# A gated two-layer block on one core: another order in the first attention, two shared chunks placed ahead of the expert tiles, plain loads for two blocks' routed rows

**Trace summary.** How to read it: one execution, slowest core, us unless ns; L and a number is a source line. 1 busy time by engine, 2 the same in 40 slices (tenths; PEclk the granted TensorE clock), 3 DMA queues, 4 the chain that set the end, 5 groups by cost and what they waited for, 6 DMA issues and landing times.

```text
span 543.5 us, 8316 instructions
## 1 busy us (share of the span) xinstructions
PE 476.3 (88%) x2688; PEld 372.5 (69%) x2688; DVE 295.9 (54%) x660; ACT 235.6 (43%) x473; POOL 180.6 (33%) x214
## 2 busy tenths in 40 slices
PE   0687789969996999999999869998799999999995
PEld 0454567757874677777778657777588878788784
DVE  2577978474333244344335589998853444544232
ACT  0254346323331444544432479988833233323322
POOL 1545304016663145345335566873200000000000
PEclk9988779998999899999999989999999999999998
DMA  7992035542223233433218702100000000010011
GB/s 277 348 300 60 1 81 131 127 90 89 91 93 119 60 120 107 144 120 109 88 59 149 145 18 59 30 2 2 1 1 0 1 12 29 0 39 1 0 40 39
DMA packets 35126, 43.18 MB, mean 79 GB/s; under 512 B 10800, under 2 KB 29104, under 8 KB 34960
## 3 DMA queue, kind: packets, MB, share of 16 engines
q1 hardware_dynamic: 30112, 27.30, 17.7%
q0 software_dynamic: 4272, 13.01, 8.7%
q10 hardware_dynamic: 704, 2.38, 1.2%
HBM read 26.05 MB, written 16.63 MB: 79 GB/s over the span
## 4 chain that ended last, share of the span: by engine, by line
PE 61%; DVE 13%; issue 9%; POOL 7%; ACT 6%; DMA 2%; SPq 0%; DVEq 0%; ACTq 0%; POOLq 0%
PE wide L850 8%; PE wide L403 7%; PE wide L405 7%; PE wide L404 7%; POOL slots_x L2054 6%; PE bank L660 4%; PE bank L403 3%; PE bank L405 3%; PE bank L404 3%; PE bank L872 3%; PE bank L873 3%; PE bank L682 2%; DMA x_sb<-in_x 1%; ACT c_e L1164 1%; PE wide L834 1%
## 5 line engine op out<-in xcount | busy, mean ns | idle before, releaser
L2061 POOL DMA_INDIRECT rows_y<-y_e,target x39 | 37.5, 962 | 67.8 <-ACT y_e L1264 66.9
L1415 DVE TENSOR_TENSOR h_sb<-s_sb,wide 128x512 f32<-128x512 f32 x32 | 22.0, 688 | 68.7 <-PE wide L405 53.8
L850 PE MATMUL wide<-wx,xe 128*128 x156 | 54.8, 475 | 1.1 <-ACT xe L1251 1.1
L1023 ACT ACTIVATE s_sb<-wide 128x512 f32<-128x512 f32 x32 | 19.1, 598 | 79.9 <-PE wide L405 79.9
L403 PE MATMUL wide<-f_xt,w_hi 128*128 128x512 f32 (+1 forms) x128 | 51.3, 401 | 0.5 <-DVE f_xt L1364 0.5
L405 PE MATMUL wide<-f_xt,w_lo 128*128 128x512 f32 (+1 forms) x128 | 50.0, 390 | 0.0
L404 PE MATMUL wide<-f_xt,w_hi 128*128 128x512 f32 (+1 forms) x128 | 49.8, 389 | 0.0
L2054 POOL DMA_INDIRECT slots_x<-xn,slot x32 | 31.8, 992 | 45.8 <-DVE slot L1752 27.8
L403 PE MATMUL wide<-xt,ws_hi 128*128 128x512 f32 x88 | 36.4, 413 | 2.9 <-DVE s_sb L1679 2.9
L850 PEld LDWEIGHTS wide<-wx,xe 128*128 128x128 f32 x156 | 30.0, 196 | 12.8 <-issue 3.3
L1226 ACT ACTIVATE s_sb<-wide 128x512 f32<-128x512 f32 x24 | 14.3, 597 | 49.4 <-PE wide L405 41.7
(11 more groups left out here) (238 smaller groups left out, 1206.4 us busy)
## 6 DMA issues: line engine op xcount, KB each, us to landing
slots_x<-fill SPq DMA_DIRECT2D x1, 5070.0 KB, 24.0
x_in<-slots_x SPq DMA_DIRECT2D x19, 260.0 KB, 2.8
stage<-in_ffn_w SPq DMA_DIRECT2D x8, 384.0 KB, 3.5
stage<-in_moe_w SPq DMA_DIRECT2D x6, 384.0 KB, 7.3
x_sb<-rows_y POOLq DMA_DIRECT2D x4, 512.0 KB, 9.5
x_sb<-rows_y POOLq DMA_DIRECT2D x2, 768.0 KB, 8.1
wx<-in_moe_w SPq DMA_DIRECT2D x10, 128.0 KB, 2.4
ctxv<-in_ctx_v ACTq DMA_DIRECT2D x1, 1024.0 KB, 8.1
```

The source lines that it names most:

```text
L850: mm = pe.matmul(bank[i % 2][:, 0:GU], xe[:, i % 3, kk * P:(kk + 1) * P], wx[:, bass.ds(at_expert[i] + kk * GU, GU)], start=kk == 0, stop= ...
L1023: act.activation(s_sb[:, c % 2, :], bank[c % 2][:, :], ACT.Silu).then_inc(done(p + "silu"), 1)
L1415: dve.tensor_tensor(h_sb[:, c % 2, :], s_sb[:, c % 2, :], bank[2 + c % 2][:, :], ALU.mult) .then_inc(done(p + "t"), 1)
L2061: pool.indirect_dma_start(out=rows_y, out_offset=bass.IndirectOffsetOnAxis(ap=target[:, i:i + 1], axis=0), in_=y_e[:, i % 4, :], in_offset ...
```

**Timings so far.**

- median of 3 runs: 545.55 us (544.24 to 548.22)
- the profiled execution: 545.21 us, span 543.5 us
- TensorE (PE) busy: 476.3 us, 88% of the span
- VectorE (DVE) busy: 295.9 us, 54%
- ScalarE (ACT) busy: 235.6 us, 43%
- GpSimd (POOL) busy: 180.6 us, 33%
- chain that ended last, by engine: PE 61%, DVE 13%, issue 9%, POOL 7%, ACT 6%

**Reference program.**

```python
x = x + tanh(g_xattn[0]) * mha16(layernorm(x), ctx, ctx, causal)   # 64 context tokens, masked by position
h = layernorm(x)
p = softmax(h @ Wr); weights, chosen = top_k(p, 2)                 # 8 experts, hidden 176 each
moe = sum_k weights[k] * swiglu(h, Wg, Wu, Wd)[chosen[k]]
shared = sigmoid(h @ Wsg) * swiglu(h, Sg, Su, Sd)                  # hidden 704
x = x + tanh(g_ffn[0]) * (moe + shared)
x = x + tanh(g_xattn[1]) * attention(layernorm(x), ctx)            # projections, RMS norms, 16 heads
x = x + tanh(g_ffn[1]) * swiglu(layernorm(x), w_gate, w_up, w_down)   # hidden 1024
```

**Patch.** In the first attention all four engines get another order. In TensorE's list the scores of group i + 1 stand ahead of the probabilities' turn of group i, and that turn and the product with the values are in the same pass of the loop, not one pass later. The values of the second attention are copied out by ScalarE, half by half, into a tile set to zero at the start, where VectorE multiplied them by a mask; means go to bank 3 and turned outputs to bank 5. The low parts of shared chunks 1 and 3 are made by GpSimd, not VectorE, and GpSimd makes the masked keys two groups ahead in two buffers. The router's exponentials stand ahead of `high(3)` and `silu(4)` in ScalarE's list. Gate and up of chunks 18 and 19 stand ahead of the tiles. Blocks 0 and 1 both take their routed rows by the plain load; the turn and the projection of block 0 stand later in TensorE's list, and block 1 is made ready before block 0's bias. In the first step of the second attention the shared additions follow the second `shift`.

```diff
-        a_kb = sb("a_kb", [P, 2, 2, 256], F32, ra)
+        a_kb = sb("a_kb", [P, 2, 2, 2, 256], F32, ra)
...
-        PARTS = ((1, 4), (4, 6), (6, 8))
+        PARTS = ((2, 4), (4, 6), (6, 8))
...
-                sp.dma_start(y_0[:, k], tokens_y[:, 0:2, k]).then_inc(done("y_0"), 16)
+                sp.dma_start(y_0[:, k], tokens_y[:, 0:4, k]).then_inc(done("y_0"), 16)
...
             turn_a(0)
-            for i in range(NG + 1):
...
+            scores_a(0)
+            keys_a(0)
+            values_a(0, 0)
+            values_a(0, 1)
+            for i in range(NG):
+                more = i + 1 < NG
+                if more:
+                    turn_a(i + 1)
+                    values_a(i + 1, 0)
+                    scores_a(i + 1)
+                keys_turn(i)
+                if more:
+                    keys_a(i + 1)
+                p_turn_a(i)
+                if more:
+                    values_a(i + 1, 1)
+                else:
                     rows_turn(0, 0, bank[4])
...
+                    rows_turn(0, 1, bank[6])
+                pv_a(i)
+                o_turn_a(i)
...
             gate(17)
             down(15)
+            gate(18)
+            up(18)
             down(16)
+            gate(19)
+            up(19)
             down(17)
...
-            gate(18)
+            gate(20)
             unit_turn(FIT - 1)
-            up(18)
+            up(20)
             expert_out(FIT - 1)
 
 
-            gate(19)
-            up(19)
             shared_tail(NG - 2, 0, bank[7])
-            gate(20)
-            up(20)
             down(18)
...
             gate(22)
             up(22)
+            down(20)
+            gate(23)
+            down(21)
             pe.wait_ge(done("b_x"), 4 * (NG - 1))
             x_turn(0, bank[7])
-            down(20)
-            gate(23)
+            down(22)
             q_proj(0, bank[7])
-            down(21)
+            down(23)
             q_turn(0, bank[7])
-            down(22)
-            down(23)
...
+            for i in range(NG):
+                more = i + 1 < NG
+                if more:
+                    q_out(i + 1)
+                    scores_out(i + 1)
+                wait(act, done("a_sub"), i + 1)
+                act.activation(a_s[:, i % 2, :], a_s[:, i % 2, :], ACT.Exp, scale=SCALE).then_inc(done("a_exp"), 1)
...
+                p_out_a(i)
+                if more:
+                    values_out(i + 1)
+                    act_split0(act, i + 1)
...
+                means_out(i)
...
+            router_exp()
             high(3)
             silu(4)
-            router_exp()
...
+            for i in range(NG):
+                dve.wait_ge(done("a_msk"), 2 * (i + 1))
+                dve.tensor_reduce(a_mx[:], by_head(a_s[:, i % 2, :], NH), AX.X, ALU.max).then_inc(done("a_mx"), 1)
                 if i == 0:
...
+                    norm_a(1)
+                shift_a(i)
+                normed_keys(i)
...
+                if i >= 1:
+                    means_in(i - 1)
+                    attended_in(i - 1)
...
+                sums_a(i)
+                if i + 2 < NG:
+                    norm_a(i + 2)
...
+                for t in fronts[1:]:
+                    next(t)
+                if mid:
+                    shift(i, 1, first)
                 if tails:
                     dve.wait_ge(done("added2"), 32)
                 for q in tails:
                     shared_add(NG - 1, q, (bank[7], bank[5])[q])
                 if tails:
                     dve.wait_ge(done("b_x"), 4 * NG)
-                for t in fronts[1:]:
-                    next(t)
-                if mid:
-                    shift(i, 1, first)
...
+            hidden(18)
             low(17)
+            hidden(19)
+            low(18)
...
             hidden(21)
             low(20)
+            routed_in(0)
+            ready(0)()
             hidden(22)
             low(21)
+            low(22)
+            routed_in(1)
             hidden(23)
+            ready(1)()
+            low(23)
             q_bias(0, bank[7])
-            low(22)
-            low(23)
-            ready(1)()
...
-                if i + 1 < NG:
-                    keys_a(i + 1)
-                if i % 2 == 0:
-                    pool_split0(pool, i)
+                if i + 2 < NG:
+                    keys_a(i + 2)
+                if i == NG - 1:
+                    pool.wait_ge(done("a_sm"), NG)
+                pool_split0(pool, i)
```

More of the change, by code:

```diff
@@ L262, in left @@
             return bk[:, 0:D].rearrange("p (f t) -> p f t", f=2)
-        PARTS = ((1, 4), (4, 6), (6, 8))
-        part_of = [None] + [n for n, (b, end) in enumerate(PARTS) for _ in range(b, end)]
+        PARTS = ((2, 4), (4, 6), (6, 8))
+        part_of = [None, None] + [n for n, (b, end) in enumerate(PARTS) for _ in range(b, end)]
         def keys_of(i, h):
@@ L513, in turn_a, with keys_a @@
                 mm.then_inc(done("a_xt_ps"), 1)
-            def keys_values(k):
+            def keys_a(k):
                 if k == 0:
                     pe.wait_ge(done("kv_in"), 32)
-                wait(pe, done("a_tmp"), 2 * (k - 1))
+                wait(pe, done("kn"), k)
                 for kk in range(2):
@@ L522, in keys_values @@
                 pe.matmul(bank[6][:, 0:D], row0, bkv[:, 0, :], start=False, stop=True).then_inc(done("k_ps"), 1)
[L523 to L531, removed]
@@ L532, in keys_values, with values_a, scores_a @@
-                mm.then_inc(done("v_ps"), 1)
-                yield
+            def values_a(k, e):
+                wait(pe, done("v1_set"), 2 * k)
+                for kk in range(2):
+                    pe.matmul(bank[7][:, e * D:(e + 1) * D], ctxt[:, kk, k, e * SK:e * SK + P], kv_raw[:, 1, kk, :],
+                              start=kk == 0, stop=False)
+                pe.matmul(bank[7][:, e * D:(e + 1) * D], row0, bkv[:, 1, :], start=False, stop=True).then_inc(done("v_ps"), 1)
+            def scores_a(k):
+                wait(pe, done("a_qt"), k + 1)
+                wait(pe, done("a_s"), 2 * k)
+                for f in range(2):
+                    for e in range(2):
+                        if f == 0:
+                            wait(pe, done("a_kb"), 2 * k + e + 1)
+                        for r in range(2):
+                            mm = pe.matmul(bank[r][own[e], f * D:(f + 1) * D], a_qt[own[r], f, e * SK:(e + 1) * SK],
+                                           a_kb[own[r], k % 2, e, f, :], start=True, stop=True)
+                            if f == 1 and e == 1:
+                                mm.then_inc(done("a_s_ps"), 1)
@@ new lines, in p_turn_a @@
+            def p_turn_a(k):
+                wait(pe, done("a_exp"), k + 1)
+                if k > 0:
+                    pe.wait_ge(done("a_xm"), k)
+                    pe.wait_ge(done("a_mc"), 2 * k)
+                for h in range(2):
+                    wait(pe, done("a_pt"), 2 * (k - 1) + h + 1)
+                    for c in range(4):
+                        cc = 4 * h + c
+                        mm = pe.transpose(bank[2 + h][:, c * P:(c + 1) * P], a_s[:, k % 2, cc * P:(cc + 1) * P], ident)
+                    mm.then_inc(done("a_pt_ps"), 1)
@@ new lines, in pv_a @@
+            def pv_a(k):
+                wait(pe, done("v_in"), 16)
+                wait(pe, done("a_pt"), 2 * k + 2)
+                wait(pe, done("a_at"), k)
+                wait(pe, done("a_tmp"), 2 * k)
+                for c in range(8):
+                    r = 32 * (c % 4)
+                    for e in range(2):
+                        at = (c // 4) * P + e * SK
+                        mm = pe.matmul(bank[5][r:r + 32, at:at + SK], ctxv[:, 2 * k + e, c * 32:(c + 1) * 32],
+                                       a_ptb[:, c, e * SK:(e + 1) * SK], start=True, stop=True)
+                mm.then_inc(done("a_pv_ps"), 1)
+                wait(pe, done("preset"), 1)
+                pe.matmul(bank[3][:, :], avg[:], ctxv[:, 2 * k:2 * k + 2, :], start=True, stop=True).then_inc(done("a_m_ps"), 1)
@@ L535, in keys_turn, with o_turn_a @@
+            def o_turn_a(k):
+                wait(pe, done("a_at"), k + 1)
+                for f in range(2):
+                    mm = pe.transpose(bank[5][:, D + f * P:D + (f + 1) * P], a_at[:, f, :], ident)
+                mm.then_inc(done("a_o_ps"), 1)
             def keys_turn(k):
@@ L545, in rows_turn @@
                 if g == 0:
-                    wait(pe, done("b_xtl"), f)
+                    wait(pe, done("kt_lo" if f == 0 else "kn"), NG)
+                elif g == 1 and f == 1:
+                    wait(pe, done("b_xtl"), 1)
                 elif g == 1 and f == 0:
-                    wait(pe, done("a_xm"), NG)
-                    wait(pe, done("a_mc"), 2 * NG)
+                    wait(pe, done("v1_set"), 2 * NG)
                 else:
@@ L560, in logits @@
                     wait(pe, done("a_at"), NG)
+                    wait(pe, done("a_tmp"), 2 * NG)
                 else:
```

(175 more changed lines are left out.)

129 lines of the change are left out of this document (30 added, 99 removed).

**Effect.** The kernel now needs 2.5% less time.

The changed kernel takes 531.28 us (median of 4 runs, 529.28 to 532.97) against 545.74 us before; the ratio is 0.9749, with a 95% interval of 0.971 to 0.9787. A ratio here is not the quotient of the two medians beside it; the two can differ by up to 0.3%, so 1 or 2 us are not resolved by them. Its profiled execution took 531.58 us with a span of 529.8 us, 13.7 us less than before.

The account below looks back on a forecast made before the run. TensorE, busy 88% of the span, was taken as the bound; gains of 7, 2.5, 3.6 plus about 1, and 2 us sum to 16 us, from 545.5 to about 530 us, range 521 to 540 us.

Parts of the forecast that it names:

- The first attention: Loop between 27 and 90 us: starting the next scores early and unloading VectorE wins 7 us, some gap, some clock.
- The two chunks: Ahead of the tiles: four shared-expert products fill TensorE's wait for the first tile, worth 3.6 us and about 1 us of clock.
- GpSimd and ScalarE: Attention's loop: either becomes its limit, lengthening each of four passes by 4 us, giving 553 us; slower had chance 0.04.
- The router's place: Router's exponentials moved up: result some 3 us earlier, TensorE's 2.7 us slot-count wait mostly gone, scatter earlier; worth 2.5 us.
- The start of the second attention: Second shift before the shared additions, block 1 ready earlier, against TensorE's 3.9 us wait for shifted scores: 2 us net.
- the later turn of block 0: Second attention's start: block 0's turn close to its scores has less work to hide the copies, costing about 0.8 us.

**Why the prediction was right in its sum and wrong in two of its terms.**

The forecast was 530 us, and 531.28 us was measured. The main cause of the gain is shown: the first attention's new order and the router's exponentials moved up. With these two alone the kernel took 532.81 us against 544.14 us, a ratio of 0.9774 where the whole change reaches 0.9749. The two chunks ahead of the tiles, the loads for two blocks and the later turns together add what these intervals (0.9738 to 0.9811 and 0.971 to 0.9787) do not separate from nothing. The gain has two parts: the attention's passes got shorter, 6.0 us, and the router's result, which starts the scatter and with it the expert tiles, moved forward, worth 5 to 7 us.

*The first attention was to give 7 us back.* With its order alone the kernel took 538.62 us against 544.6 us, so it gave 6.0 us, and in the traces of the kernel before and the changed one the first logits start 6.0 us earlier (74.95 to 68.98 us; 3.9 to 6.3 us earlier in the five traces with the new order). The step held, and its reason, some of TensorE's gap and some clock, is to be seen: from 14 us to the first logits both kernels have 336 matrix instructions, for which TensorE was busy 46.3 us at a granted clock of 0.86 before and 41.7 us at 0.93 now, and its idle time fell from 14.7 to 13.3 us. VectorE's idle time there fell from 15.8 to 9.1 us. The end of the gain is visible too: VectorE's busy time between 48 and 69 us rose from 16.95 to 20.04 of 21 us, and TensorE's longest waits between 26 and 69 us are for VectorE's normed keys (5.2 us); so VectorE most likely bounds the passes now. GpSimd and ScalarE, which the prediction feared would become the limit and cost 4 us a pass, were busy 7.66 and 11.96 us between 48 and 69 us.

*The router's place was to give 2.5 us.* This term was too small by more than half. Added to the attention's order, it took the kernel from a ratio of 0.9899 to 0.9774, 1.25% or 6.8 us; by the medians, each against its own runs of the kernel before, it is 5.4 us (a gain of 6.0 us grown to 11.3); in the two traces the first tile starts 5.7 us earlier, counted from the first logits (96.82 and 91.10 us). The prediction priced the 2.7 us for which TensorE waited ahead of the slot counts. It said that the scatter starts earlier, but gave that no price, and it is as large again: in the same two traces the scatter stands 9.5 and 7.0 us behind the slot counts. ScalarE and VectorE in the kernel before:

```profile
99.98 0.29 DVE L1720 TENSOR_TENSOR r_z<-lg,r_m 128x128 f32<-128x128 f32 x1
...
102.81 0.60 ACT L1226 ACTIVATE s_sb<-wide 128x512 f32<-128x512 f32 x1 [0.69 <-PE wide L405]
103.42 1.28 ACT L1244 ACT_TABLE_LOAD   x1
104.72 0.31 ACT L1244 ACTIVATE r_p<-r_z 128x128 f32<-128x128 f32 x1
...
112.38 1.28 ACT L1226 ACT_TABLE_LOAD   x1 [7.23 <-DVE h_lo L1687]
...
114.30 0.69 DVE L1681 TENSOR_TENSOR s_sb<-s_sb,wide 64x512 f32<-64x512 f32 x1 [2.00 <-ACT s_sb L1226]
```

The exponential's input was ready at 100.3 us in the kernel before, and the exponential started at 104.72 us, behind a silu that itself waited for a product, and behind the 1.28 us table load; in the changed kernel the input is ready at 92.86 us and the exponential starts at 92.90 us. So 4.4 us of waiting are gone, where the prediction had put the router's result some 3 us earlier. The next silu then needs its own table back, and in the old order that second load also stood on the way to the slots: VectorE waited 2.00 us behind it. GpSimd's 32 scatters take 47 to 49 us from the first to the last in all eight traces, so, as long as TensorE waits for the first tile, as it did for 3.6 us, each us at their start is one at the tile. With the exponentials alone put back in the changed kernel, the scatter and the first tile both came 3.7 us later. The rows showed the wait and its cause; the step that failed was to price a chain by the wait of one engine on it.

The Trainium skill, in "ScalarE: Activation LUTs", section "What ACT_TABLE_LOAD costs", puts a load at about 1283 ns and adds a drain of about 1380 ns to every switch. The trace agrees on the load, 1.28 us each time; of such a drain it shows nothing here, since in the kernel before the load begins 0.01 us after the end of the silu ahead of it.

*The two chunks were to fill the 3.6 us ahead of the tiles and to bring 1 us of clock.* The wait was filled, but not all of it was gain. With the chunks put back behind the tiles, the kernel's span was 532.5 us against 529.8 us, and the stretch from the last expert product to the first scores of the second attention took 30.4 us against 30.2, with 5.5 us more products in it (24 matmuls at 0.23 us). TensorE's rows of that stretch, first with only the attention and the router changed, then with the chunks alone put back, then in the changed kernel:

```profile
core 0: us, PE busy (x) PEld busy (x) DVE busy (x) ACT busy (x) POOL busy (x), PEclk, DMA share, GB/s
268.39:293.35 24.96, 24.96 (x118) 20.03 (x116) 13.10 (x27) 8.68 (x18) 10.37 (x13) 1.00 0.73 144
266.38:296.78 30.40, 25.20 (x117) 20.26 (x116) 18.25 (x33) 8.93 (x19) 14.17 (x17) 1.00 0.60 126
264.88:295.10 30.22, 23.04 (x94) 17.91 (x92) 16.70 (x30) 6.70 (x15) 14.57 (x18) 0.89 0.61 127
```

Without the 5.5 us of products TensorE was idle for 7.2 us there and not 5.2, and it was busy 23.0 us, at a clock of 0.89, for work that by the row above it takes about 19.7 at full clock (an estimate: 25.2 less 5.5). So about 2 us of the moved time came back as idle time and 3.3 us as slower products. The stretch did not get shorter, most likely because it hangs on the routed rows and on what stands behind them in the lists. What stayed by the traces is 2.5 us in the tiles, where the first products no longer run at a lowered clock: the clock granted in the first 10 us of the tiles was 0.66 with the chunks put back, as the tiles began behind the wait, and 1.00 in the changed kernel. The first tile itself starts 1.0 us later. The medians (534.65 against 531.28 us; the ratios 0.9846 and 0.9749, 5.3 us apart) allow more, with intervals that just touch, so the size of this term, forecast at 4.6 us, is not settled. The step that failed is its reason: the prediction took a filled wait for a whole gain and did not ask what the moved work had been covering where it came from.

*The start of the second attention was to win 2 us.* It won nothing. Two kernels that differ in this start alone, with its loads for two blocks and its later turns (attention and router new and the chunks behind the tiles in both), have spans of 532.1 us with the old start and 532.5 us with the new, and from the last expert product to the third scores they take 47.2 and 48.6 us. Inside it both halves of the step are to be seen. The second shift ahead of the shared additions did what was said: the third scores come 18.2 us behind the first in both kernels with the new start, and 22.2 us with the old one. But the first scores come 30.4 us behind the last expert product and not 25.0. With the old start TensorE was busy all through that stretch; with the new one it idles for 5.2 us, 3.3 for block 0's turned tokens, 1.1 for a low part and 0.8 for the turned queries. The prediction had put what the later turn of block 0 leaves uncovered at about 0.8 us: that is the term that failed. VectorE's timeline of the changed kernel shows why its products are late there:

```profile
276.59 1.42 DVE L1827 TENSOR_TENSOR x_sb<-x_sb,y 128x512 f32<-128x512 f32 x2 [4.13 <-DMA y<-rows_y]
278.04 0.75 DVE L1624 BATCH_NORM_STATS2 stat<-x_sb 128x6 f32<-128x256 f32 x2
278.83 0.25 DVE L1629 BATCH_NORM_AGGREGATE mv<-stat 128x2 f32<-128x6 f32 x2
279.00 0.66 DVE L1718 TENSOR_TENSOR s_sb<-s_sb,wide 128x512 f32<-128x512 f32 x1
...
282.93 4.05 DVE L1827 TENSOR_TENSOR x_sb<-x_sb,y 128x512 f32<-128x512 f32 x2
287.01 0.69 DVE L1720 TENSOR_TENSOR s_sb<-s_sb,wide 64x512 f32<-64x512 f32 x1
```

VectorE stands idle for 4.13 us until block 0's rows land and only then makes the product of chunk 22; block 1's additions, 4.05 us long, stand ahead of chunk 23, and ScalarE's copy of the turned tokens waits behind chunk 23 in turn. That is the Trainium skill's "strict FIFO" for ScalarE, VectorE and GpSimd ("Perfetto Trace Analysis", section "Tensor Engine Instruction (MATMUL, LD_WEIGHTS)"), and the trace agrees: the last up product of chunk 22 ended by 275.2 us, and VectorE's product of that chunk started at 279.00, behind the addition. Yet neither this order nor the wider load alone is shown to be the cause: with the finished products moved ahead of the additions the kernel took 531.58 us, and TensorE waited 5.3 us for block 0's normed tokens instead (two of its four runs, the traced one among them, were about 2 us shorter than the changed kernel's median, and the other two as much longer); with one block by the plain load it took 531.61 us, and VectorE waited 6.36 us for block 1's adding DMA. In these runs the wait moved to what stands next to the routed rows. Which part of the new start costs the 5.4 us ahead of the first scores was not taken apart further.

So the sum came out because errors cancelled, which was luck: the attention and the router's place gave 6.0 and 5.4 us by the medians (5.5 and 6.8 by the ratios) where 7 and 2.5 were forecast, and the chunks and the new start together 3.1 us (1.4 by the ratios, not separated from nothing) where 4.6 and 2 were.

**What to carry to other kernels.**

A serial chain that ends in the start of a long transfer is worth its own length, not the wait of the one engine where it shows: look for when an instruction's input was ready and when it ran. Before work is moved into a wait, look at what it covers in its old place; a wait that is filled on one side may open on the other. In a fixed list, a product behind an instruction that waits for a DMA waits for the DMA too, but a new order may only move the wait, as it did here to block 0's normed tokens: ask what else stands on the same data.

**What was not expected of the hardware.**

The same work on VectorE took two to nearly three times as long while GpSimd worked. The subtraction of the maxima took 2.47 us beside GpSimd's weight split, and 1.23 us while GpSimd was idle. The timeline of the changed kernel, GpSimd's two rows first:

```profile
32.42 2.10 POOL L1984 TENSOR_TENSOR a_kb<-ctxt,quad 128x512 f32<-128x512 f32 x2
34.48 1.81 POOL L1956 TENSOR_TENSOR ws_lo<-stage,ws_hi 128x768 fp32r<-128x768 f32 x1
...
34.91 2.47 DVE L1538 TENSOR_TENSOR a_s<-a_s,a_mx 128x1024 f32<-128x1024 f32 x1
47.16 1.23 DVE L1538 TENSOR_TENSOR a_s<-a_s,a_mx 128x1024 f32<-128x1024 f32 x1
```

The subtraction ends at 37.38 us, 1.09 us behind the end of the weight split at 36.29. Block 1's two routed additions took 4.05 us beside GpSimd's issues of DMAs and its bias addition, and block 0's two, of the same size, 1.42 us without. The Trainium skill, "SBUF — State Buffer", section "SBUF: two separate sides", tells of a port pair that VectorE and GpSimd share and that the one that starts first holds for its whole instruction, where VectorE has two operands in SBUF and GpSimd reads SBUF. The subtraction beside the weight split is such a pair, and the trace agrees: it was through about one ordinary length behind the split's end. That makes weight splits on GpSimd dearer than their place off the chain suggests, here by 1.24 us of VectorE's time.
